# A selective scan whose output sum is shared by VectorE, ScalarE and TensorE, with the squares on GpSimd and B and C kept in fp32

## The edit

In the first stage B and C come out of one fp32 product of 16 rows, are copied once by ScalarE and go to DRAM together; TensorE turns C straight from that copy. The bf16 pieces are gone, and the loop over the groups is written out in full for four of the engines (ScalarE keeps its loop). In the scan stage the turned blocks 0 to 3 and 7 stay with VectorE. Blocks 4, 5 and 6 are scaled by C on ScalarE, and TensorE adds them over n by a product with the identity that accumulates in PSUM (512 and 256 columns in a unit); VectorE adds the two sums to `y_acc` once in a sequence. GpSimd squares every tenth state and sums the squares over n, and TensorE sums them over channels once in a sequence, not in every unit. The second, exact scan reads B and C from DRAM; it does not run with these inputs.

```diff
-    b_rows = nc.dram_tensor("b_rows", (N, TOK), F32, kind="Internal").ap()
+    bc_rows = nc.dram_tensor("bc_rows", (2 * N, TOK), F32, kind="Internal").ap()
...
-            pick = sb("pick", [3 * Q, N, P], BF16)
-            pick_c = sb("pick_c", [3 * Q, N], BF16)
-            bc3 = sb("bc3", [3 * Q, TOK], BF16)
...
-            wbc = sb("wbc", [P, KD, 3 * Q])
+            wbc = sb("wbc", [P, KD, 2 * N])
...
-            top = [sb(f"top{s}", [3 * Q, CH], BF16) for s in range(2)]
-            rest = [sb(f"rest{s}", [3 * Q, CH]) for s in range(2)]
-            mid = [sb(f"mid{s}", [3 * Q, CH], BF16) for s in range(2)]
-            b_f32 = [sb(f"b_f32{s}", [N, CH]) for s in range(2)]
-            b_kept, b_sent = sem("b_kept"), sems("b_sent")
+            bc = [sb(f"bc{s}", [2 * N, CH]) for s in range(2)]
+            bc_kept, bc_sent = sem("bc_kept"), sems("bc_sent")
...
-                    sp.wait_ge(c_made, 1)
-                    for q in range(3):
-                        for k in range(KD):
-                            sp.dma_start(wbc[:, k, q * Q:q * Q + 2 * N], W_bc_t[k * P:(k + 1) * P, :])\
-                              .then_inc(c_loaded, 16)
+                    sp.dma_start(wbc[:], W_bc_t.rearrange("(k p) n -> p k n", p=P)).then_inc(c_loaded, 16)
...
-                    def store_b(j, s):
-                        sp.wait_ge(b_kept, j + 1)
-                        sp.dma_start(b_rows[:, ds(j * CH, CH)], b_f32[s][:]).then_inc(b_sent[s], 16)
+                    def store_bc(j, s):
+                        sp.wait_ge(bc_kept, j + 1)
+                        sp.dma_start(bc_rows[:, ds(j * CH, CH)], bc[s][:]).then_inc(bc_sent[s], 16)
...
-                    steps(sp, GROUPS, step, 4)
+                    for g in range(GROUPS):
+                        step(g // 4, g % 4, g)
...
-                        dve.wait_ge(top_made, j + 1)
-                        dve.tensor_tensor(rest[s][:], bank[0:3 * Q, 4, :], top[s][:], ALU.subtract)\
-                           .then_inc(rest_made, 1)
-
-                    def parts(j, s):
-                        dve.wait_ge(mid_made, j + 1)
-                        dve.wait_ge(rest_made, j + 1)
-                        here = ds(j * CH, CH)
-                        dve.tensor_copy(bc3[0:Q, here], top[s][0:Q, :]).then_inc(parts_made, 1)
-                        dve.tensor_copy(bc3[Q:2 * Q, here], mid[s][Q:2 * Q, :]).then_inc(parts_made, 1)
-                        dve.tensor_tensor(bc3[2 * Q:3 * Q, here], rest[s][2 * Q:3 * Q, :], mid[s][2 * Q:3 * Q, :],
-                                          ALU.subtract).then_inc(parts_made, 1)
...
                     def keep_c(j):
                         dve.wait_ge(c_turned, j + 1)
                         dve.tensor_copy(c_tok[:, ds(j * GT, GT), :],
-                                        bank[:, 7, 0:GT * N].rearrange("p (i n) -> p i n", n=N))\
+                                        bank[:, 7, 0:GT * 2 * N].rearrange("p (i n) -> p i n", n=2 * N)[:, :, N:2 * N])\
                            .then_inc(c_kept, 1)
...
-                        wait(pe, rest_made, j)
+                        wait(pe, bc_kept, j)
                         for k in range(KD):
-                            last = pe.matmul(bank[0:3 * Q, 4, :], wbc[:, k, :], xT[:, k, here],
+                            last = pe.matmul(bank[0:2 * N, 4, :], wbc[:, k, :], xT[:, k, here],
                                              start=(k == 0), stop=(k == KD - 1))
                         last.then_inc(projected, 1)
 
-                    def turn_c(j):
-
-                        pe.wait_ge(parts_made, 3 * (j + 1))
+                    def turn_c(j, s):
+                        pe.wait_ge(bc_kept, j + 1)
                         pe.wait_ge(c_kept, j + 1)
                         for i in range(GT):
-                            last = pe.matmul(bank[:, 7, i * N:(i + 1) * N], bc3[:, ds(j * CH + i * P, P)],
-                                             pick_c[:], start=True, stop=True)
+                            last = pe.transpose(bank[:, 7, i * 2 * N:(i + 1) * 2 * N], bc[s][:, i * P:(i + 1) * P],
+                                                ident[0:2 * N, 0:2 * N])
                         last.then_inc(c_turned, 1)
...
-                        if not isinstance(g, int) or g > 3:
-                            turn_c(g - 4)
+                        if not isinstance(g, int) or g > 2:
+                            turn_c(g - 3, 1 - s)
...
-                        wait(act, parts_made, 3 * (j - 1))
+                        wait(act, c_turned, j - 1)
                         if not isinstance(j, int) or j > 1:
-                            act.wait_ge(b_sent[s], (j - s) * 8)
-                        act.activation(b_f32[s][:], bank[0:N, 4, :], ACT.Copy).then_inc(b_kept, 1)
-                        act.activation(top[s][:], bank[0:3 * Q, 4, :], ACT.Copy).then_inc(top_made, 1)
+                            act.wait_ge(bc_sent[s], (j - s) * 8)
+                        act.activation(bc[s][:], bank[0:2 * N, 4, :], ACT.Copy).then_inc(bc_kept, 1)
...
-                        act.wait_ge(rest_made, j + 1)
-                        act.activation(mid[s][:], rest[s][:], ACT.Copy).then_inc(mid_made, 1)
...
+            sq_one = sb("sq_one", [P, KD, NORMS])
+            scaled = [sb(f"scaled{s}", [P, 3 * D]) for s in range(2)]
...
-            TURN, SQ = 4, 7
+            TURN, SUM, SUM_SQ = 4, 6, 7
+            STEPS = ((0, 1), (2, 3), (4, 5), (6,), (7,))
+            ON_DVE, ON_ACT = (0, 1, 4), (2, 3)
+            BY_DVE, BY_ACT, BY_PE = len(ON_DVE), len(ON_ACT), len(STEPS)
+
+            norms_in_psum = bank[:, SUM_SQ, D:D + NORMS]
...
-                    def square(j):
-                        act.wait_ge(scanned, 2 * (j + 1))
-                        wait(act, sq_summed, j - 1)
-                        act.activation(sq[j % 2][:], state[j % STATES][:, :, 0:T:SEG], ACT.Square).then_inc(sq_made, 1)
-
-                    clamp_dt(0)
-                    for j in range(UNITS):
+                    def tanhs(j):
                         b, n = j // N, j % N
                         if n == 0:
                             act.wait_ge(dt_made, b + 1)
@@ -677,22 +641,61 @@
                         for k in range(KD):
                             last = act.activation(tanh_z[:, k, :], dtT4[:, k, b, :], ACT.Tanh, scale=a_neg[:, k, n:n + 1])
                         last.then_inc(tanh_made, 1)
+
+                    def exps(j, k):
                         act.wait_ge(tanh_made, j + 1)
-                        for k in range(KD):
-                            wait(act, scanned, 2 * (j - 1) + k + 1)
-                            act.activation(decay(k), tanh_z[:, k, :], ACT.Exp, scale=DA_HALF / SHARP)\
-                               .then_inc(decay_made, 1)
+                        wait(act, scanned, 2 * (j - 1) + k + 1)
+                        act.activation(decay(k), tanh_z[:, k, :], ACT.Exp, scale=DA_HALF / SHARP).then_inc(decay_made, 1)
+
+                    def scale_y(j, q):
+                        b, n = j // N, j % N
+                        order = ON_ACT.index(q)
+                        act.wait_ge(turned, BY_PE * j + q + 1)
+                        wait(act, y_summed, BY_ACT * (j - 2) + order + 1)
+                        for i, t in enumerate(STEPS[q]):
+                            at = (t - 4) * D
+                            last = act.activation(scaled[j % 2][:, at:at + D],
+                                                  bank[:, TURN + (BY_PE * j + q) % 2, i * D:(i + 1) * D], ACT.Copy,
+                                                  scale=c_tok[:, b * TB + t, n:n + 1])
+                        last.then_inc(y_scaled, 1)
+
+                    clamp_dt(0)
+                    tanhs(0)
+                    exps(0, 0)
+                    exps(0, 1)
+                    for j in range(UNITS):
+                        b, n = j // N, j % N
+                        if j + 1 < UNITS:
+                            tanhs(j + 1)
+                            exps(j + 1, 0)
                         if j > 0:
-                            square(j - 1)
+                            scale_y(j - 1, 2)
+                            scale_y(j - 1, 3)
+                        if j + 1 < UNITS:
+                            exps(j + 1, 1)
                         if n == 1 and b + 1 < NB:
                             clamp_dt(b + 1)
-                    square(UNITS - 1)
+                    scale_y(UNITS - 1, 2)
+                    scale_y(UNITS - 1, 3)
 
                 @block.gpsimd
                 def _(pool):
                     def times_dt(b, k):
                         pool.wait_ge(dt_made, b + 1)
                         pool.tensor_tensor(gT[:, k, b, :], gT[:, k, b, :], dtT4[:, k, b, :], ALU.mult).then_inc(g_made, 1)
+
+                    def square(j):
+                        b, n = j // N, j % N
+                        pool.wait_ge(scanned, 2 * (j + 1))
```

(152 more changed lines are left out.)

25 lines of the change are left out of this document (11 added, 14 removed).

## The program it belongs to

```python
def step(h, inp):
    t, x_t, dt_t, B_t, C_t = inp
    dA = jnp.exp(soft_clamp(dt_t[:, :, None] * A[None], -8.0, 8.0, 0.5))
    h = h * dA + (dt_t * x_t)[:, :, None] * B_t[:, None, :]
    hnorm = jnp.sqrt(jnp.sum(h.astype(jnp.float32) ** 2, axis=(1, 2), keepdims=True))
    scale = jnp.minimum(20.0 / (hnorm + 1e-08), 1.0).astype(h.dtype)
    h = jnp.where(t % 10 == 0, h * scale, h)
    y = jnp.einsum('bdn,bn->bd', h, C_t) + D_param * x_t
    return (h, y)

dt = soft_clamp(softplus(einsum('bld,ed->ble', x, W_dt) + b_dt), 0.001, 0.1, 0.5)
Bp = einsum('bld,nd->bln', x, W_B)
Cp = einsum('bld,nd->bln', x, W_C)
...
x = x + _L0_attn_ref(_layernorm(x), ...)     # the steps above, over 1,024 tokens
x = x + _L0_ffn_ref(_layernorm(x), ...)      # 15 experts, top 3, and a shared expert
```

## The kernel as it stood

| stretch of the span, us | PE busy | DVE busy | ACT busy | POOL busy | granted PE clock |
|---|---|---|---|---|---|
| 90 to 120 (first stage) | 24.35 | 26.88 | 17.50 | 16.86 | 0.83 |
| 500 to 600 (scan stage) | 59.97 | 99.93 | 62.99 | 65.03 | 0.50 |

### Profiler output for the unedited kernel

How to read it: one execution, slowest core, us unless ns; L and a number is a source line. 1 busy time by engine, 2 the same in 40 slices (tenths; PEclk the granted TensorE clock), 3 DMA queues, 4 the chain that set the end, 5 groups by cost and what they waited for, 6 DMA issues and landing times. The chain is left out here.

```text
span 1972.1 us, 25412 instructions
## 1 busy us (share of the span) xinstructions
PE 1507.6 (76%) x5706; PEld 1002.9 (51%) x5706; DVE 1227.6 (62%) x2365; ACT 739.4 (37%) x1188; POOL 1110.1 (56%) x1068
## 2 busy tenths in 40 slices
PE   4874556666666669268889419999999999996997
PEld 2332445555555559235555306666666666664554
DVE  6886999999999968622222304444444444443498
ACT  3556666656666512011111003333333333332210
POOL 5554866777667423166567856666666666663000
PEclk9887555555555555579899759999999999998999
DMA  4222223233232156087673102222222222223995
GB/s 137 98 90 92 87 98 107 84 109 107 107 107 79 61 170 190 7 182 141 126 135 98 33 24 81 86 88 88 86 89 87 87 88 87 87 89 108 329 318 213
DMA packets 138419, 220.93 MB, mean 112 GB/s; under 512 B 21485, under 2 KB 103637, under 8 KB 138325
## 3 DMA queue, kind: packets, MB, share of 16 engines
q1 hardware_dynamic: 100389, 137.94, 22.1%
q0 software_dynamic: 27840, 60.96, 9.8%
q10 hardware_dynamic: 10096, 20.86, 5.2%
HBM read 153.16 MB, written 66.53 MB: 111 GB/s over the span
## 5 line engine op out<-in xcount | busy, mean ns | idle before, releaser
L722 PE MATMUL bank<-ident,state 128*128 128x128 f32 x1024 | 248.2, 424 | 210.3 <-DVE y_acc L775 190.4
L1641 PE MATMUL bank<-arena_dt,xgT 128*128 x832 | 393.9, 596 | 0.1
L708 POOL TENSOR_TENSOR state<-arena_x,b_all 128x1024 f32<-128x1024 f32 x128 | 305.4, 2403 | 141.8 <-DMA b_all<-b_rows 73.4
L722 PEld LDWEIGHTS bank<-ident,state 128*128 128x128 f32 x1024 | 192.1, 217 | 256.8 <-DVE state L765 237.0
L1726 DVE TENSOR_TENSOR hid<-bank,arena_x 128x512 f32<-128x512 f32 x208 | 143.9, 692 | 250.5 <-PE bank L1641 250.5
L765 DVE TENSOR_TENSOR_SCAN state<-bank,state 128x1024 f32<-128x1024 f32 x128 | 292.1, 2283 | 9.7 <-POOL state L708 9.6
L1600 POOL DMA_INDIRECT choice_out<-ye,ids x208 | 204.6, 984 | 164.4 <-DVE ye L1740 161.3
L1591 POOL DMA_INDIRECT xg<-x_norm,tokens x208 | 200.6, 964 | 85.2 <-issue 61.0
L1478 POOL DMA_INDIRECT row_choice<-choice,to_row x192 | 190.3, 991 | 56.5 <-issue 51.6
L1658 PE MATMUL bank<-arena_x,gluT 128*128 x832 | 213.9, 380 | 0.0
L775 DVE SCALAR_TENSOR_TENSOR y_acc<-bank,c_tok,y_acc 128x256 f32<-128x256 f32 x512 | 210.0, 475 | 1.5 <-PE bank L722 1.3
(11 more groups left out here) (161 smaller groups left out, 2081.1 us busy)
## 6 DMA issues: line engine op xcount, KB each, us to landing
b_all<-b_rows SPq DMA_DIRECT2D x64, 512.0 KB, 3.7
arena_x<-choice_out SPq DMA_DIRECT2D x64, 384.0 KB, 6.8
xin<-in_x SPq DMA_DIRECT2D x16, 512.0 KB, 3.9
x_skip<-xin SPq DMA_DIRECT2D x16, 512.0 KB, 2.9
y_acc<-x_skip SPq DMA_DIRECT2D x8, 1024.0 KB, 5.4
x_mid<-y_acc SPq DMA_DIRECT2D x8, 1024.0 KB, 4.3
x<-x_mid SPq DMA_DIRECT2D x16, 512.0 KB, 4.7
x_norm<-xnb SPq DMA_DIRECT2D x16, 512.0 KB, 3.2
```

Of the source, the lines that this page charges most:

```text
L708: pool.tensor_tensor(state[j % STATES][:, :, here], gT[:, :, b, here], b_all[j % 2][:, here].unsqueeze(1).to_broadcast([P, KD, TH]), ALU.m ...
L722: last = pe.transpose(bank[:, TURN + p % 2, i * D + k * P:i * D + (k + 1) * P], state[j % STATES][:, k, t0:t0 + P], ident[:])
L1641: last = pe.matmul(bank[:, 2 + s, :], xgT[s][:, k, :], w1[:, k, ds(e_no * (2 * F), 2 * F)], start=(k == 0), stop=(k == KD - 1))
```

## Forecast, written ahead of the run

The prediction took VectorE to bound the scan stage, with GpSimd close behind, and TensorE to bind the first stage after the change. It summed 1967 - 51 (scan stage) - 28 (first stage) = 1888 us, between 1858 and 1918.

## Timing with the edit

Run time went down by 3.6%.

The changed kernel takes 1893.24 us (1890.26 to 1898.19, four runs) against 1964.91 us before on the same chip: the ratio is 0.9642, with a 95% interval of 0.9621 to 0.9662. It is 3.6% or about 72 us faster. The profiled execution took 1890.26 us, with a span of 1888.5 us. (A correction to the description of the change: ScalarE's loop over the groups is written out as well, so it is all five engines.)

The account below looks back on a forecast made before the run.

Parts of the forecast that it names:

- The unit: Scan stage: three additions, 1.16 us, leave a unit of 7.50 us, giving 6.34; 6.9 us on average against 7.7.
- The term for VectorE's own work: Scan stage: eight units at 50.7 us plus make_dt, check and addition of sums give some 54 us a sequence.
- waits between engines: Scan stage: VectorE needs 6.7 us a unit, GpSimd comes close, so the average unit is 6.9 us; 51 us saved.
- The small operations for the squares: GpSimd in the scan stage: fifteen a sequence at an estimated 0.6 us, 9 us of its about 54 with gaps.
- the two wide sums of a unit: TensorE in the scan stage: 512 and 256 columns take about 1.7 us at 0.50 clock, fitting a gap between turns.
- what the forecast feared: Scan stage: slow fp32 sums delay the last turn, unit 8 us; no first-stage gain, about 1985 us; chance of slower 0.03.
- The first stage: First stage: VectorE's removed operations and wait total 49 us, but TensorE then binds, leaving about 28 us of saving.
- TensorE would bind next: First stage: TensorE, 81% busy at a clock of 0.83, then binds at about 8 us a group.

## Review

### Why the prediction was right, and where its sum was off

The forecast was 1888 us in a range of 1858 to 1918 us; the kernel took 1893 us, and 1965 us before on the same chip.

**The main cause.** VectorE bounds the scan stage, and the change takes three of its eight additions out of each of 64 units. Of all the parts of the change this is what makes the scan stage faster: with three additions of the same size put back, and ScalarE's scaling, TensorE's sums and GpSimd's squares all kept, the stage went from 464.5 back to 515.8 us (507.2 before the change), and the whole kernel from 0.964 to 0.990 of the time before.

**The unit.** The forecast took 1.16 us from a unit of 7.50 us and expected 6.34; an undisturbed unit took 6.32 us. With all that comes once in a sequence it expected 6.9 us on average after 7.7; from the first to the last scan it was 6.98 after 7.66. The term for VectorE's own work, 54 us for the eight units of a sequence with `make_dt`, the check and the new addition of the sums, was right too: VectorE was busy for 427.8 us in eight sequences, 53.5 us each. The additions fell by 210.0 - 134.3 = 75.7 us, and adding the sums to `y_acc` gave 5.5 + 3.3 = 8.8 us back.

**The term that was off: waits between engines.** The forecast gave the average unit 0.2 us over VectorE's own need, 13 us in all, and so a saving of 51 us. The stage saved 42.7 us. VectorE's idle time in it rose from 507.2 - 494.2 = 13.0 to 464.5 - 427.8 = 36.7 us, that is by 23.7 us. Two waits make up nearly all of it. The first, 11.5 us, is for GpSimd, which the forecast named as close to full but did not follow through a sequence: it stands idle for 4.6 to 7.0 us in five of the eight, since a load of B stands behind a store and a load of 1 MB in one DMA queue (with B loaded ahead of them GpSimd no longer waited for B, nor VectorE for GpSimd, inside the stage), and at 89% busy in all it has not won that back when its two multiplications by dt come, right behind which VectorE's waits stand. The second, 11.5 us more than before, is for turned blocks. Of these waits, 12.8 us in all, 9.1 us are for the block that stands behind ScalarE's scaling. Once in each of seven sequences ScalarE runs a tanh over 2,048 elements first, and the scaling, the last turn and VectorE come late by 1.1 to 1.5 us (2.8 us more lie in the last unit and 0.9 in two units at a low clock of TensorE):

```profile
243.45 1.99 ACT L633 ACTIVATE arena_dt<-arena_dt,tanh_bias 128x2048 f32<-128x2048 f32 x1
245.34 2.17 ACT L642 ACTIVATE tanh_z<-arena_dt,a_neg 128x1024 f32<-128x1024 f32 x2
247.54 1.03 ACT L648 ACTIVATE bank<-tanh_z 128x1024 f32<-128x1024 f32 x1
248.51 1.19 ACT L657 ACTIVATE scaled<-bank,c_tok 128x256 f32<-128x256 f32 x3
```

```profile
249.93 0.48 DVE L802 SCALAR_TENSOR_TENSOR y_acc<-bank,c_tok,y_acc 128x256 f32<-128x256 f32 x1 [1.22 <-PE bank L735]
```

These are timelines of the changed kernel, of ScalarE and then of VectorE: the four groups of ScalarE follow without a gap from 243.45 to 249.70, and VectorE's addition of block 7 starts only behind them. That moving this tanh would win the time back was not tried.

**GpSimd.** The small operations for the squares were estimated at 0.6 us each; they took 578 and 624 ns. That GpSimd would not bind by its throughput was right. But the waits for it can't simply be removed. With B loaded ahead of the store VectorE no longer waited for GpSimd inside the stage, and the kernel was no faster (0.966 of the time before, against 0.964), because `make_dt`, which had run in 1.2 us beside an idle GpSimd, took 3.1 us beside a busy one: 11.6 us more, for 11.5 us of waits gone. A forecast of mine for that kernel, 6 to 13 us faster, missed for this reason.

**TensorE: a term that was far too small, and luck.** The forecast put the two wide sums of a unit at 1.7 us at a clock of 0.50, from 43.2/64 = 0.68 us for 512 columns in the first stage. That row holds only half of the records. The program has 64 such products and the trace 128 records, two for each fp32 product, and the other 64 stand in a row of the kernel before that the forecast left out:

```profile
L545 PE MATMUL bank<-arena_x,wdt 128*128 128x512 f32 x64 | 34.1, 681 | 0.0
```

A product took (43.2 + 34.1)/64 = 1.21 us at a clock of 0.83, which makes 1.21 x 1.5 x 0.83 / 0.50 = 3.0 us for both sums, an estimate. In the changed kernel they took (89.0 + 44.7)/64 = 2.1 us a unit, at a mean clock of 0.83:

```profile
L745 PE MATMUL bank<-scaled,ident 128*128 128x512 f32 x128 | 89.0, 786 | 0.0
L750 PE MATMUL bank<-scaled,ident 128*128 128x256 f32 x128 | 44.7, 436 | 0.0
```

That this did little harm was luck: the forecast counted on a clock of 0.50, and the mean granted clock of the stage rose to 0.83, so that many sums ran at the upper of the two levels (1.00, or 2.4 GHz). One unit of the changed kernel shows what the lower level (0.50, or 1.2 GHz) would have done:

```profile
512.27 2.28 DVE L792 TENSOR_TENSOR_SCAN state<-bank,state 128x1024 f32<-128x1024 f32 x1
...
513.79 1.92 PE L745 MATMUL bank<-scaled,ident 128*128 128x512 f32 x2
...
515.50 1.06 PE L750 MATMUL bank<-scaled,ident 128*128 128x256 f32 x2
...
518.89 0.48 DVE L802 SCALAR_TENSOR_TENSOR y_acc<-bank,c_tok,y_acc 128x256 f32<-128x256 f32 x1 [0.59 <-PE bank L735]
...
519.29 2.28 DVE L792 TENSOR_TENSOR_SCAN state<-bank,state 128x1024 f32<-128x1024 f32 x1
```

From 513.5 to 516.4 us the granted clock was 0.50. The sums took from 513.79 to 516.56, 2.8 us, the turned blocks behind them came late, VectorE waited, and the unit lasted 7.02 us instead of 6.32. At a clock of 1.00, from 405.45 to 406.90 us, they took 1.45 us. So what the forecast feared, the last block waiting behind the sums, did happen where the clock was low, with a unit of 7.0 us and not of 8. From this one unit I estimate that a stage at 0.50 throughout would have kept 7.50 - 7.02 = 0.5 of the 1.2 us that a unit gained; no run shows it. The higher clock alone is no gain either: with three additions put back on VectorE it was 0.77, and the scan stage was 8.6 us longer than before the change.

**The first stage.** The forecast gave 28 us, from VectorE at 90% with four operations and a wait removed, and TensorE binding next at about 8 us a group. A group went from 10.37 to 8.36 us and the stage became 25.1 us shorter. With the new first stage and the old scan stage the kernel took 0.985 of the time before, and its first scan started at 175.6 us. Writing out the loops was no part of the forecast; with the loops back on four engines the first scan started 3.8 to 4.7 us later, so they are the smaller part of the 25 us; how the rest divides between the operations removed, TensorE's own loop and its clock no run shows. That TensorE would bind next did not come out: its granted clock from 60 to 120 us was 0.97 instead of 0.83, and it was 86% and VectorE 87% busy, so that neither was full. That a group still took about the 8 us of the forecast is in part luck. ScalarE had a new wait here, 19.1 us from 60 to 120 us, for the store of B and C; whether that sets the length of a group was not tested.

### What to carry to other kernels

When one engine is 100% busy, count its operations in a unit and take away whole ones, even at the price of more work elsewhere: 75.7 us of additions gone brought 42.7 us, with 8.8 us for combining the sums and 23.7 us of new waits. Charge the waits of work that comes once in several units (a table function, a store and load of a large buffer), since each is felt when the engine that bounds the stage has to wait for it. Count the products of the program against the records before pricing one: here an fp32 product left two. Before removing an idle time of GpSimd, see which VectorE operation with its data in SBUF runs inside it, as that may pay for the gain.

### What the hardware showed that I had not expected

A VectorE `tensor_scalar` of 128x2048 fp32 from SBUF to SBUF took 1212 to 1227 ns at best. Beside a GpSimd at work it took up to 3143 ns, and values between (a median of 1512 ns in the kernel before) occur too. GpSimd's square of 206 elements went from 0.56 to 1.54 us in the same encounter. VectorE's scans kept their 2280 ns, and its additions from PSUM their 470 to 475 ns, with GpSimd at 70% and at 89%.

A product of fp32 numbers left two records in the trace, and a turn of a 128x128 block one.

TensorE's granted clock was 0.50 (1.2 GHz) through the scan stage of the kernel before, with turns and sums of squares on an engine 61% busy. With the same turns and two wide sums a unit, 67% busy, it went to and fro between 0.50 and 1.00 (2.4 GHz) and averaged 0.84, and the median turn fell from 421 to 274 ns. What raised it no run here shows.
